# Head attention on TensorE: the values of head u-3 ahead of the transposes of head u-2

### What is the reference?

```python
q = _split_heads(hidden_states @ Wq + bq)
k = _split_heads(hidden_states @ Wk + bk)
v = _split_heads(hidden_states @ Wv + bv)
ctx = _local_attention(q, k, v)                       # softmax(q k / 8) v over a window of keys
idx = _global_index(q)                                # bos, the 62 largest norms, eos
qg = jnp.take_along_axis(q, idx[..., None], axis=-2)
g_probs = jax.nn.softmax(jnp.einsum('nhqd,nhkd->nhqk', qg, k) / math.sqrt(d), axis=-1)
g_ctx = jnp.einsum('nhqk,nhkd->nhqd', g_probs, v)
ctx = ctx.at[bn, bh, idx].set(g_ctx)
```

### What does the change do?

In TensorE's loop over the turns, the values of head u-3 are issued ahead of the transposes of head u-2. The waits inside each of the two functions stay as they were, and so do the programs of the other engines.

```diff
                     ins.then_inc(ssign_full, 1)
+                if u >= 3:
+                    head_values(u - 3)
                 if 2 <= u <= NU + 1:
                     head_turn(u - 2)
-                if u >= 3:
-                    head_values(u - 3)
```

### Where does the old version spend its time?

One profiled execution on the slowest core, in us unless ns is written; L12 is line 12 of the kernel. 1 busy time (PEld: TensorE's weight loads), 2 busy tenths in 40 slices (PEclk: granted clock), 3 DMA queues, 4 the chain that ended last, 5 costly groups with the idle time before them and its releaser, 6 DMA issues.

```text
span 1253.5 us, 14759 instructions
## 1 busy us (share of the span) xinstructions
PE 1203.0 (96%) x5874; PEld 1002.1 (80%) x5874; DVE 780.1 (62%) x1068; ACT 492.3 (39%) x710; POOL 99.1 (8%) x149
## 2 busy tenths in 40 slices
PE   5999999999999999999999999999999999999963
PEld 4888888778888888888888888888778888789961
DVE  5332358875766746748657567444454437789997
ACT  4331334453432533443435325412233225566641
POOL 3000000000000000000000000000010012315541
PEclk8999999999999999999999999999999999999985
DMA  5222022232042141330421422341313100100001
GB/s 206 79 92 98 1 101 73 95 134 101 35 168 101 60 142 67 105 132 34 168 94 39 151 87 72 130 157 43 153 68 134 68 34 34 34 1 18 19 1 34
DMA packets 16580, 105.44 MB, mean 84 GB/s; under 512 B 2432, under 2 KB 2560, under 8 KB 4736
## 3 DMA queue, kind: packets, MB, share of 16 engines
q1 hardware_dynamic: 16224, 104.48, 23.0%
q0 software_dynamic: 288, 0.02, 0.1%
HBM read 102.38 MB, written 2.11 MB: 83 GB/s over the span
## 4 chain that ended last, share of the span: by engine, by line
PE 89%; DVE 6%; POOL 2%; ACT 1%; issue 1%; DMA 0%; POOLq 0%; DVEq 0%; ACTq 0%
PE psum L1643 53%; PE psum L1787 23%; PE psum L2033 3%; PE psum L1740 2%; PE psum L2017 2%; PE psum L1984 1%; PE psum L1994 1%; PE psum L1989 1%; PE psum L1653 1%; DVE hmax L1414 1%; PE psum L1997 1%; PE psum L1944 1%; PE psum L1678 0%; DVE stat L903 0%; POOL slot L509 0%
## 5 line engine op out<-in xcount | busy, mean ns | idle before, releaser
L1643 PE MATMUL psum<-slot,xT 128*128 128x512 f32 x1776 | 450.4, 391 | 0.9 <-issue 0.9
L1643 PEld LDWEIGHTS psum<-slot,xT 128*128 128x128 f32 x1776 | 332.4, 188 | 69.5 <-issue 1.3
L1643 PE MATMUL psum<-xT,slot 128*128 128x512 f32 x744 | 172.3, 391 | 0.6 <-POOL slot L509 0.6
L1787 PE MATMUL psum<-slot,qT 128*128 128x512 f32 x680 | 163.7, 392 | 2.3 <-DVE slot L1073 1.3
L1643 PEld LDWEIGHTS psum<-xT,slot 128*128 128x128 f32 x744 | 138.8, 188 | 30.0 <-POOL slot L509 1.0
L1787 PEld LDWEIGHTS psum<-slot,qT 128*128 128x128 f32 x680 | 126.4, 188 | 29.0 <-issue 3.3
L1787 PE MATMUL psum<-slot,qs 128*128 128x512 f32 x504 | 118.4, 389 | 0.0
L664 ACT CAST slot<-slot_raw 128x2048 fp32r<-128x2048 f32 x39 | 74.8, 1919 | 100.4 <-PE psum L1643 55.9
L1787 PEld LDWEIGHTS psum<-slot,qs 128*128 128x128 f32 x504 | 94.5, 188 | 19.6
L1643 PE MATMUL psum<-xslot,xT 128*128 128x512 f32 x240 | 93.5, 389 | 0.0
L1073 DVE TENSOR_TENSOR slot<-slot_raw,slot 128x2048 fp32r<-128x2048 f32 x39 | 89.0, 2287 | 4.8 <-ACT slot L664 3.6
(11 more groups left out here) (236 smaller groups left out, 1444.1 us busy)
## 6 DMA issues: line engine op xcount, KB each, us to landing
slot_raw<-in_keys_dram SPq DMA_DIRECT2D x25, 1024.0 KB, 4.8
slot_raw<-in_values_dram SPq DMA_DIRECT2D x17, 1024.0 KB, 4.8
xslot_raw<-in_values_dram SPq DMA_DIRECT2D x15, 1024.0 KB, 4.8
xslot_raw<-in_keys_dram SPq DMA_DIRECT2D x7, 1024.0 KB, 4.8
xres<-in_x_dram SPq DMA_DIRECT2D x8, 512.0 KB, 4.5
raw<-in_wq_dram SPq DMA_DIRECT2D x4, 1024.0 KB, 6.5
raw<-in_wk_dram SPq DMA_DIRECT2D x4, 1024.0 KB, 4.8
raw<-in_wv_dram SPq DMA_DIRECT2D x4, 1024.0 KB, 4.8
```

Source lines behind the costliest of these rows:

```text
L1643: ins = nc.tensor.matmul(dst, st(a), mov(c), start=first and n == 0, stop=last and n == 2, skip_group_check=shared)
L1787: ins = nc.tensor.matmul(psum[:, bank0 + m, :], q_part(f, a, c, m), half_rows(k_buf(g, (K_LO if b else K_HI)[f]), c), start=first and b == ...
```

### How long did it take before?

| | before |
|---|---|
| median of 3 runs | 1253.59 us (1253.23 to 1255.48) |
| profiled execution | 1255.42 us, span 1253.5 us |
| busy over the span | PE 96%, DVE 62%, ACT 39%, POOL 8% |
| PE, DVE, ACT busy in 1140 to 1160 us | 19.85, 18.86, 13.10 us of 20 |
| PE, DVE, ACT busy in 1200 to 1220 us | 12.30, 19.03, 8.83 us of 20 |
| granted TensorE clock, 1080 to 1200 us | 1.00 |
| first and last matmul of the values | 1082.4 and 1212.3 us |
| distance of two groups of values in the chain, heads 0 to 15 | 2.29 us (1105.93 to 1108.21) |

### Faster or slower?

Slower: a run takes 0.9% more time than it did.

| | before | after |
|---|---|---|
| median of the timed runs | 1254.53 us (4 runs) | 1266.06 us (4 runs, 1264.74 to 1268.04) |
| ratio after to before | | 1.009 (95% interval 1.0078 to 1.0102) |
| span of the profiled execution | 1253.5 us | 1262.8 us |
| granted TensorE clock, 1080 to 1200 us | 1.00 | 1.00 |
| first row maximum of the heads to the start of VectorE's last sum of heads | 1077.2 to 1213.2: 136.0 us | 1074.9 to 1222.4: 147.5 us |

The kernel became slower by 11.5 us, and the interval of the ratio leaves out 1. The stretch of the head turns alone is longer by 11.5 us.

A forecast was written before the change was run, and what follows sets the result against it. The prediction took TensorE to bound the stage from head 16 on. It summed 1253.6 us before, 13 us for longer turns and 3 us at the end to 1269.6 us, and forecast 1268 us, between 1257 and 1275.

The forecast's parts named there:

- almost nothing to fill: TensorE from head 16 on: it hardly ever waits, 0.5 us in all for ScalarE's copy ahead of the transposes.
- a loop over the transposes, ScalarE's copy and the values: Turns from head 16 on: 0.69 + 0.59 + 0.11 + 0.10 + 0.84 = 2.33 us, longer than 1.99, so 0.34 us more a turn.
- some turns lose time before already: Turns slowed by transposes of the routing and a late VectorE absorb part: 48 times 0.34 is 16 us, 13 counted.
- Next to no loss in the first 16 heads: First 16 heads, whose turns take 2.29 us: a turn should grow by almost nothing.
- the last two or three copies: End of the head turns: no scores hide these copies, which delays the last values by about 3 us.
- The sum, 1269.6 us: Whole kernel: 1253.6 us before, plus 13 us for the turns and 3 us at the end.
- The strongest way to the other side: Head turns: copy finishes within the scores, values fill 0.5 us of waits, 1253.1 us; chance of the same time 0.08.

### Why the prediction held, and which terms were off

The main cause: the change leaves TensorE too little work to cover ScalarE's copy of the transposed head. In the traces TensorE's groups run in the order of issue. Before, the first group that needed the copy was the next head's transposes; the values of an older head and the next scores lay ahead of them, and TensorE's own work took 1.99 us from one group of transposes to the next. After, it is the values of the same head, and only the scores lie ahead of them. From head 16 on that is 1.01 us of TensorE's own work from the start of the transposes to the weight load of the values. The copy needs longer: it starts 0.65 us after the transposes, takes 0.59 us, and the weight load follows 0.04 us later, 1.28 us in all. So TensorE waits in nearly every turn, and a turn becomes the loop transposes, copy, values, transposes of 2.23 us, where its own work is 1.97 to 1.99 us. The kernel goes from 1254.53 to 1266.06 us.

Three kernels show that it is this loop. With the values of one head older in the same place the kernel took 1254.63 us, beside 1255.52 for the kernel before on that chip: the same order and the same buffers, and nothing lost. With the copy cut into two halves, so that the values start 0.2 us earlier, it took 1257.07 us. With the new order in the first tile alone, where the scores are longer and a turn of TensorE's own work is 2.28 us, it took 1255.15 us.

The share of each part, from the two traces: the turns of the first tile, 30.2 us before and 30.1 after, nothing; from the scores of head 16 to those of head 63, 95.6 us before (1111.14 to 1206.70) and 104.6 after (1108.78 to 1213.40), +9.1 us, or 0.19 us for each of 47 turns; from the last scores to VectorE's last sum of heads, 6.5 before and 9.0 after, +2.5 us. Together 11.5 us, the measured difference.

Point by point:

- That there was almost nothing to fill (0.5 us of waits for the copy in all before): held. No gain shows anywhere.
- That a loop over the transposes, ScalarE's copy and the values now sets a turn: held, but it was sized at 2.33 us and measured 2.23. This is the term that was mis-sized most: 0.34 us a turn, 16 us in all, became 0.24 us and 11 to 12 us. Two pieces of it were too long. From the end of the copy to the weight load it was 0.04 us, not 0.11; the 0.11 us had been read where transposes waited for the copy. From the start of the transposes to the copy it was 0.65 us, not 0.69; the 0.69 us had been read where the transposes started together with their own weight load and took 0.65 us, while in the loop the load runs 0.11 us ahead and they take 0.61. From the weight load of the values to the next transposes the estimate held: 0.10 + 0.84 = 0.94 us forecast, 0.95 measured.
- That some turns lose time before already and absorb part of the loss: counted as 3 of 16 us by judgement. Before, a turn took 2.03 us on the mean over heads 16 to 63, not the 1.99 us of an undisturbed one (1.94 us in the last tile), so the turns lost some 2 to 3 us that the longer loop swallows. With the loop of 2.23 us that leaves 9.1 us, where 13 was forecast.
- Next to no loss in the first 16 heads: held; with the new order in that tile alone the ratio to before is 1.0001. The loop of 2.23 us is shorter there than TensorE's own turn of 2.28 us; the forecast loop of 2.33 us would have been longer.
- That the last two or three copies, which have no scores to hide them, cost 3 us: 2.5 us in the trace. With the old order put back behind the last scores the tail was 7.4 us instead of 9.0, but the time, 1.0083 of before against 1.009, is too uncertain to confirm it.
- The sum, 1269.6 us, was lowered to a forecast of 1268 without a reason given; measured were 1266.06. The forecast is nearer to the measured time than its parts: it stood 14.4 us above a before of 1253.6 us, and the growth was 11.5 us over 1254.53. That the median of before came out 0.9 us higher with a fourth run is luck.
- The strongest way to the other side, that the copy ends within the scores: it does so only in the first tile, and no other turn gained.

TensorE's wait is the same in turn after turn. The Trainium skill, Perfetto Trace Analysis, section Optimization Strategy, says that a bubble that repeats on the engine that should be saturated can mean too little SBUF or PSUM for the next tile. Here the trace shows such a bubble ahead of the values, in all but two turns from head 16 on, and with the values of one head older it is gone (1254.63 us) with no buffer added: it was the distance in the queue.

### What carries over to other kernels?

In a software pipeline across engines, count for each result how much work the in-order engine has between issuing the input of the other engine's step and reading its output, and compare it with that step and its two handovers; a swap of two groups that looks neutral can move all of one group out of that space. If the order has to be changed, read a result of one turn earlier, or hand over the other engine's result in pieces. Here the loop through two engines cost nothing where it was shorter than TensorE's own turn (2.23 against 2.28 us), and set the turn where it was longer (2.23 against 1.97 us). And don't take a term from a group that waits for something else or has another neighbour; two such terms made this loop 0.1 us too long.

### What did the runs show of the hardware?

- The handovers are short. From the end of the transposes' record to the start of ScalarE's copy it is 0.04 us (1151.29 to 1151.33; the ends of matmuls are modelled), and from the end of the copy to the weight load of the values 0.04 us (1151.92 to 1151.96). Where transposes waited for the copy, their weight load came 0.11 us behind it (1154.16 to 1154.27 before). Why the two differ isn't shown.
- The distance between the first matmuls of two groups depends on whether the weight load could run ahead. From values to transposes it is 0.86 us with the load 0.09 us ahead (1111.03 to 1111.89, with the values of one head older) and 0.95 us where load and matmul start together after a wait (1151.96 to 1152.91, after). Counted from the weight load it is 0.95 us in both.
- It depends on the neighbour too: transposes were followed 0.49 us later by values (before) and 0.36 us later by scores (after). The sum of a turn without waits is nearly the same (1.99 us before, 1.97 with the new order and the values of one head older).
- Two copies of 256 columns took 0.65 us together on ScalarE, one of 512 columns 0.59 us: the cut cost 0.06 us of ScalarE and gave TensorE its data 0.2 us earlier.
